# Inverse RMS of attention as a power on POOL, and lambda formed within the projections

### What does this kernel compute?

```python
xn = _layernorm(x, axis=-1)
...
energy = jnp.einsum('bqhad,bkhad->bahqk', qd, kd)
energy = jnp.where(causal, NEG, energy)
scores = jax.nn.softmax(energy / np.sqrt(D), axis=-1)
lam = (jnp.exp(jnp.sum(lq1 * lk1, -1)) - jnp.exp(jnp.sum(lq2 * lk2, -1)) + LAM_INIT)[None, :, None, None]
diff = scores[:, 0] - lam * scores[:, 1]
diff = jax.nn.softmax(jnp.where(causal, NEG, diff), axis=-1)
att = jnp.einsum('bhqv,bvhd->bqhd', diff, v)
att = att * jax.lax.rsqrt(jnp.mean(att * att, axis=-1, keepdims=True) + EPS) * rms_w
att = att * (1.0 - LAM_INIT)
...
x = x + (att.reshape(b, s, E) @ Wo) * silu(ffn(xn))
```

### What was edited?

The block `_lambda` goes. Its constants are loaded by `_front`'s SyncE under the semaphore `cload`, which TensorE and ScalarE wait for at their start and VectorE after the first tile's moments. The lambda inputs are loaded in `_project`, where `neglam` is formed between the units of the projection. In attention ScalarE's logarithm and exponential of the mean square go; VectorE scales the mean square in an operation of its own, and POOL raises it to the power -0.5, three steps after it squared.

```diff
@@ -98,6 +98,7 @@
     ones_rd = dt("ones_rd", [1, 128], F32, "ExternalInput")
     ones_cd = dt("ones_cd", [128, 1], F32, "ExternalInput")
     eps1d = dt("eps1d", [128, 1], F32, "ExternalInput")
+    half4d = dt("half4d", [128, 4], F32, "ExternalInput")
     onesd = dt("onesd", [128, 128], F32, "ExternalInput")
     idfd = dt("idfd", [128, 128], F32, "ExternalInput")
     out = dt("out", [T, E], F32, "ExternalOutput")
@@ -115,6 +116,7 @@
         neglam = sbuf("neglam", [128, 16], F32)
         rmsr_s = sbuf("rmsr_s", [128, 128], F32)
         thr = sbuf("thr", [128, 4], F32)
+        half4 = sbuf("half4", [128, 4], F32)
         wsu_s = sbuf("wsu_s", [1, 1], F32)
         wsd_s = sbuf("wsd_s", [1, 1], F32)
         combo = sbuf("combo", [1, 1], F32)
@@ -140,14 +142,15 @@
             xn = attT[:, :].rearrange("p (f t) -> p f t", f=16)
             pw = [alloc(pk, f"pw{i}", [128, 16, 256], BF16) for i in range(2)]
             xload = [sem(f"n_ld{i}") for i in range(3)]
+            cload, lload = sem("c_ld"), sem("l_ld")
             wload = [sem(f"p_wl{i}") for i in range(3)]
             with ExitStack() as px:
                 xt = [alloc(px, f"xt{i}", [128, 2048], F32) for i in range(3)]
-                _lambda(nc, sem, dve, locals())
                 _front(nc, sem, dve, locals())
             kg0 = alloc(pk, "kg0", [128, 2 * T], BF16)
             vg0 = alloc(pk, "vg0", [128, T], BF16)
             qh01 = [alloc(pk, f"qh{i}", [128, 2 * T], BF16) for i in range(2)]
+            laml = [alloc(pk, f"lam_l{i}", [128, 16], F32) for i in range(4)]
             _project(nc, sem, dve, locals())
             kg1 = pw[0][:, :, :].rearrange("p a b -> p (a b)")
             vg1 = pw[1][:, 0:8, :].rearrange("p a b -> p (a b)")
@@ -156,63 +159,6 @@
             _wo(nc, sem, dve, attT, locals())
         _ffn(nc, sem, dve, locals())
     return nc
-
-
-def _lambda(nc, sem, dve, g):
-    loaded, mul, mm, ex, sub, rep = (sem("l_" + n) for n in
-                                     ("ld", "mul", "mm", "ex", "sub", "rep"))
...
-        loads = [(g["tri_s"], g["trid"]), (g["h128b_s"], g["h128bd"]),
-                 (g["h128f_s"], g["h128fd"]), (g["idn_s"], g["idnd"]),
-                 (g["onr"], g["ones_rd"]), (g["onc"], g["ones_cd"]),
-                 (g["rmsr_s"], g["rmswd"]), (g["eps1_s"], g["eps1d"]),
-                 (g["ones_s"], g["onesd"]),
-                 (g["idf_s"], g["idfd"]), (g["nh128b_s"], g["nh128bd"])] + list(zip(l, g["lqk"]))
-        with nc.Block() as blk:
-            @blk.gpsimd
-            def _(e):
-                for t in range(3):
-                    e.dma_start(out=g["xt"][t][:, :],
-                                in_=g["x"][t * 128:(t + 1) * 128, :]).then_inc(g["xload"][t], 16)
-
-            @blk.sync
-            def _(e):
-                for d, s in loads:
-                    e.dma_start(out=d[:, :], in_=s[:, :]).then_inc(loaded, 16)
-
-            @blk.vector
-            def _(e):
-                e.wait_ge(loaded, 16 * len(loads))
-                e.tensor_mul(l[0][:, :], l[0][:, :], l[2][:, :])
-                e.tensor_mul(l[1][:, :], l[1][:, :], l[3][:, :]).then_inc(mul, 1)
-                e.wait_ge(ex, 1)
-                dve(e, e.tensor_sub(lamrow[:, :], row1[:, :], row2[:, :]))
-                e.tensor_scalar(lamrow[:, :], lamrow[:, :], float(LAM), -1.0, AO.add,
-                                AO.mult).then_inc(sub, 1)
-
-            @blk.tensor
-            def _(e):
-                e.wait_ge(loaded, 16 * len(loads))
-                e.wait_ge(mul, 1)
-                e.matmul(p0[0:1, 0:16], g["onc"][:, :], l[0][:, :], start=True, stop=True)
-                e.matmul(p1[0:1, 0:16], g["onc"][:, :], l[1][:, :],
-                         start=True, stop=True).then_inc(mm, 1)
-                e.wait_ge(sub, 1)
-                e.matmul(p2[:, 0:16], g["onr"][:, :], lamrow[:, :],
-                         start=True, stop=True).then_inc(mm, 1)
-
-            @blk.scalar
-            def _(e):
-                e.wait_ge(mm, 1)
-                e.activation(row1[:, :], p0[0:1, 0:16], AF.Exp)
-                e.activation(row2[:, :], p1[0:1, 0:16], AF.Exp).then_inc(ex, 1)
-                e.wait_ge(mm, 2)
-                e.copy(out=g["neglam"][:, :], in_=p2[:, 0:16]).then_inc(rep, 1)
 
 
 def _front(nc, sem, dve, g):
@@ -245,8 +191,9 @@
         with nc.Block() as blk:
             @blk.gpsimd
             def _(e):
-                for t in range(3, 16):
-                    e.wait_ge(xnd, t - 2)
+                for t in range(16):
+                    if t >= 3:
+                        e.wait_ge(xnd, t - 2)
                     e.dma_start(out=xt[t % 3][:, :],
                                 in_=x[t * 128:(t + 1) * 128, :]).then_inc(ld[t % 3], 16)
                     if t == 5:
@@ -261,6 +208,12 @@
 
             @blk.sync
             def _(e):
+                for n in ("eps1", "idn", "h128b", "nh128b", "idf", "ones", "h128f", "tri",
+                          "rmsr", "onr", "onc", "half4"):
+                    to = g[n + "_s"] if n + "_s" in g else g[n]
+                    src = {"rmsr": "rmswd", "onr": "ones_rd", "onc": "ones_cd"}.get(n, n + "d")
+                    e.dma_start(out=to[:, :], in_=g[src][:, :]).then_inc(g["cload"], 16)
+
                 def store_v(t):
                     e.wait_ge(ve, t + 1)
                     e.dma_start(out=v_h.rearrange("p (g k d) -> p g k d", g=KVH, k=16)[:, :, t, :],
@@ -324,6 +277,7 @@
                                              g["idn_s"][:, :])
                         op.then_inc(tp, 1)
 
+                e.wait_ge(g["cload"], 16 * 12)
                 for t in range(4):
                     turn(t)
                 hadamard(0, 0)
@@ -517,6 +473,7 @@
     wl = g["wload"]
     qst = [sem(f"p_qst{i}") for i in range(3)]
     tl = [sem(f"p_tl{i}") for i in range(3)]
+    lmul, lmm, lex, lsub = (sem("l_" + n) for n in ("mul", "mm", "ex", "sub"))
     reda, red, col, wmm, rt, wrep = (sem("w_" + n) for n in ("reda", "red", "col", "mm", "rt", "rep"))
     wkq, wffn, xn = g["wkq"], g["wffn"], g["xn"]
     qT_h, kT_h, ws = g["qT_h"], g["kT_h"], [g["wsu_s"], g["wsd_s"]]
@@ -533,6 +490,8 @@
         acc = sb("acc", [128, 64])
         cols = [sb("ucol", [128, 1]), sb("dcol", [128, 1])]
         rtmp = [sb("rtmpu", [1, 1]), sb("rtmpd", [1, 1])]
+        row1, row2, lamrow = sb("row1", [1, 16]), sb("row2", [1, 16]), sb("lamrow", [1, 16])
+        laml = g["laml"]
         psP = [ph.enter_context(nc.psum_tensor(f"psP{i}", [128, 512], F32)) for i in range(NP)]
         psM = ph.enter_context(nc.psum_tensor("psM", [128, 512], F32))
 
@@ -542,6 +501,8 @@
         with nc.Block() as blk:
             @blk.sync
             def _(e):
+                for l, d in zip(g["laml"], g["lqk"]):
+                    e.dma_start(out=l[:, :], in_=d[:, :]).then_inc(g["lload"], 16)
                 for c in range(2):
                     e.dma_start(out=ctab[c][:, :], in_=g["cd"][c][:, :]).then_inc(tab, 16)
                     e.dma_start(out=stab[c][:, :], in_=g["sd"][c][:, :]).then_inc(tab, 16)
@@ -594,7 +555,17 @@
                                       xn[:, ec, (i % 4) * 512:(i % 4 + 1) * 512],
                                       start=(ec == 0), stop=(ec == 15))
                     op.then_inc(mm, 1)
+                    if n == 60:
+                        e.wait_ge(lmul, 2)
+                        for k in range(2):
+                            e.matmul(psM[0:1, 16 + 16 * k:32 + 16 * k], g["onc"][:, :], laml[k][:, :],
+                                     start=True, stop=True).then_inc(lmm, 1)
+                    if n == 70:
+                        e.wait_ge(lsub, 1)
+                        e.matmul(psM[:, 48:64], g["onr"][:, :], lamrow[:, :],
+                                 start=True, stop=True).then_inc(lmm, 1)
                     if n == 148:
+                        e.wait_ge(wrep, 1)
                         e.wait_ge(col, 2)
                         for k in range(2):
                             e.matmul(psM[0:1, k:k + 1], g["onc"][:, :], cols[k][:, :],
@@ -621,6 +592,13 @@
                         e.wait_ge(rope, n - 2)
                     e.copy(out=Xs[b][0:64, :], in_=ps[64:128, :])
                     e.copy(out=Xs[b][64:128, :], in_=ps[0:64, :]).then_inc(sw, 1)
+                    if n == 64:
+                        e.wait_ge(lmm, 2)
+                        e.activation(row1[:, :], psM[0:1, 16:32], AF.Exp)
+                        e.activation(row2[:, :], psM[0:1, 32:48], AF.Exp).then_inc(lex, 1)
+                    if n == 74:
+                        e.wait_ge(lmm, 3)
+                        e.copy(out=g["neglam"][:, :], in_=psM[:, 48:64]).then_inc(wrep, 1)
                     if n == 156:
                         e.wait_ge(wmm, 5)
                         e.copy(out=g["thr"][:, 0:2], in_=psM[:, 4:6])
@@ -652,6 +630,16 @@
                         if nj % 2 == 0:
                             magnitude(nj)
```

(45 more changed lines are left out.)

### What did one profiled run look like?

The page is one execution under the profiler, slowest core; times in us unless marked ns, Lnnn a source line. Parts: engine busy times, 40 slices in busy tenths (PEclk is TensorE's granted clock), DMA queues, the critical chain, the costliest instruction groups (busy, mean ns, idle before and its releaser), DMA issues. The chain is left out here.

```text
span 3130.8 us, 44547 instructions; the slowest of 8 cores (3105.1 to 3130.8 us)
## 1 busy us (share of the span) xinstructions
PE 2621.2 (84%) x12992; PEld 1236.8 (40%) x12992; DVE 2059.2 (66%) x2945; ACT 1638.3 (52%) x3244; POOL 541.4 (17%) x673
## 2 busy tenths in 40 slices
PE   4876999999956666666666679979999999999998
PEld 2432444444423333333333334434443444444443
DVE  3774777777668887888887855515799646825820
ACT  3542444444379999999999931123333252053121
POOL 0000000000023332333332310000003301410423
PEclk9998999999967787787877789989999999999999
DMA  5512987877367778788788679942213522622444
GB/s 142 155 50 88 271 219 208 215 205 207 114 126 152 148 148 171 148 147 174 148 156 164 129 180 281 263 132 61 88 56 101 167 61 95 198 68 91 135 153 149
DMA packets 482399, 466.83 MB, mean 149 GB/s; under 512 B 342897, under 2 KB 384370, under 8 KB 464754
## 3 DMA queue, kind: packets, MB, share of 16 engines
q1 hardware_dynamic: 441762, 352.82, 43.7%
q0 software_dynamic: 40400, 111.16, 15.6%
HBM read 342.26 MB, written 73.40 MB: 133 GB/s over the span
## 5 line engine op out<-in xcount | busy, mean ns | idle before, releaser
L811 ACT ACTIVATE eb<-psE 128x1024 bf16<-128x1024 f32 (+7 forms) x768 | 608.7, 876 | 2.3 <-PE psE L779 1.9
L592 PE MATMUL psP<-attT,pw 128*128 128x512 bf16 x2560 | 555.4, 380 | 13.6 <-PEq L245 10.9
L1262 PE MATMUL psD<-dnw,K 128*128 128x512 fp8e4 x2048 | 453.6, 384 | 14.4 <-ACT gb L1323 8.7
L592 PEld LDWEIGHTS psP<-attT,pw 128*128 128x128 bf16 x2560 | 250.7, 98 | 317.3 <-issue 17.5
L1231 PE MATMUL psU<-fxq,upw 128*128 128x512 bf16 x1536 | 349.6, 381 | 17.7 <-DMA upw<-w_h 17.7
L822 ACT ACTIVATE P<-eb,R 128x128 bf16<-128x128 bf16 (+15 forms) x256 | 332.7, 1300 | 38.3 <-DMA PT<-P 34.2
L775 PE MATMUL psE<-kg,qh 128*128 128x512 bf16 (+3 forms) x640 | 221.6, 447 | 154.7 <-ACT eb L811 140.7
L775 PE MATMUL psE<-pw,qh 128*128 128x512 bf16 (+3 forms) x640 | 216.7, 437 | 151.5 <-ACT eb L811 150.3
L1262 PEld LDWEIGHTS psD<-dnw,K 128*128 128x128 bf16 x2048 | 202.4, 99 | 266.2 <-issue 33.1
L1411 POOL TENSOR_TENSOR gb<-gb,fsx 128x512 f32<-128x512 f32 x64 | 93.5, 1460 | 972.7 <-ACT gb L1323 951.8
L1323 ACT ACTIVATE gb<-psD,beta 128x512 f32<-128x512 f32 x64 | 44.0, 688 | 414.1 <-PE psD L1262 344.7
(11 more groups left out here) (170 smaller groups left out, 4215.9 us busy)
## 6 DMA issues: line engine op xcount, KB each, us to landing
w<-wffn SPq DMA_DIRECT2D x64, 1024.0 KB, 7.1
aw<-wffn POOLq DMA_DIRECT2D x64, 512.0 KB, 6.0
ow<-wffn SPq DMA_DIRECT2D x32, 1024.0 KB, 11.7
upw<-w_h SPq DMA_DIRECT2D x128, 256.0 KB, 2.6
dnw<-w_h SPq DMA_DIRECT2D x64, 512.0 KB, 4.6
pw<-wkq POOLq DMA_DIRECT2D x20, 1024.0 KB, 14.4
xt<-x POOLq DMA_DIRECT2D x16, 1024.0 KB, 5.6
qT_h<-qkst POOLq DMA_DIRECT2D x32, 512.0 KB, 5.1
```

The lines of the kernel that those rows point to most:

```text
L592: op = e.matmul(psP[n % NP][:, :], wst[u % 3][:, ec, (i // 4) * 128:(i // 4 + 1) * 128], xn[:, ec, (i % 4) * 512:(i % 4 + 1) * 512], start ...
L811: e.activation(eb[c][t % (4 - c)][:, b * 128:(b + nb) * 128], psE[u % 3][:, 0:nb * 128], AF.Exp, scale=ISQ, accum_out=Za[:, a:a + 1]).then ...
L1262: op = e.matmul(psD[i][:, :], K2[:, 8 * k8 + k, i * 128:(i + 1) * 128], dnw[n % 3][:, k, :], start=(k8 == 0 and k == 0), stop=(k8 == 3 and ...
```

### How long did it take before?

| | |
|---|---|
| time, median of 3 (lowest) | 3128.96 us (3126.19) |
| profiled execution: time, span of the core shown | 3132.32 us, 3130.8 us |
| PE busy over the span | 84% |
| ACT busy over the span; from 900 to 1800 us | 52%; 861.86 us |
| DVE busy from 900 to 1800 us | 734.92 us |
| POOL busy over the span; from 900 to 1800 us | 17%; 283.16 us |
| granted TensorE clock from 900 to 1800 us | 0.77 |
| ACT's idle time ahead of the second exponential that ends with a transposed P (L822) | 34.2 us |
| first three loads of x, longest time to landing | 17.6 us |

### What happened to the run time?

About level: a run takes 0.19% more time than it did.

The changed kernel took 3134.64 us (median of 22 runs, lowest 3128.37) against 3128.23 us (22 runs) of the kernel before. The ratio is 1.0019, with a 95% interval of 1.0012 to 1.0027: slower, by a fifth of a per cent, where 20 us less were forecast. Some executions of either kernel fall into a slower state, in which the cores of one die show a lower granted clock; the medians include them, the ratios here leave them out. The profiled execution took 3132.69 us, with a span of 3131.1 us on its slowest core; that of before took 3132.32 us, some 4 us above its own median. The two traces therefore show where time moved, but can't show all of the 6 us.

What follows compares the result with a forecast made beforehand. The prediction took TensorE to bound the projections and ScalarE attention. From 3129 us it took 10 us for the front and 10 us for attention, with a little back for POOL's delays: 3110 us, range 3088 to 3132.

Steps and rivals of the forecast that it cites:

- the lead of the start: Front, ahead of the projections: without lambda's own block, the first Hadamard products come 10 us earlier.
- ScalarE's relief: Attention: dropping 64 logarithms and 64 exponentials frees 128 x 0.09 = 12 us on ScalarE, 10 us counted as gained.
- in attention ScalarE sets the pace: Attention: ScalarE, busy 385.43 us of 400, was taken as the limit, against VectorE's 330.43.
- the new operation: Attention: one more small VectorE operation in a chain, some 0.35 us for each of 64 groups.
- The power on POOL: Attention: POOL, busy 125.45 us of 400, can take 64 powers of 128x4, assumed 1 to 2 us each.
- The forecast danger: Attention: powers of 8 us or more delay diagonal masks, ScalarE starves some 90 us, 3200 us; slower by over 2%: 0.05.
- Nothing behind it gives that back: Behind the front: the 10 us lead is kept, since the projections are TensorE alone, 200.00 us busy of 200.

### Why was the prediction wrong?

The prediction said 3110 us, within 3088 to 3132, by 10 us saved at the start and 10 us in attention. The kernel took 3134.64 us, above that range and 0.19% more than before.

**Main cause: an operation added to VectorE's chain, which paces attention.** The change needs the mean square scaled, and does it in a VectorE operation of its own. It looks like this in the changed kernel's timeline:

```profile
1357.93 0.68 DVE L864 TENSOR_REDUCE ms<-sqb 128x4 f32<-128x512 f32 x1
...
1358.72 0.16 DVE L865 TENSOR_TENSOR ms<-ms,zz 128x4 f32<-128x4 f32 x1
...
1358.99 0.17 DVE L866 TENSOR_SCALAR ms<-ms 128x4 f32<-128x4 f32 x1
1359.09 0.16 DVE L829 TENSOR_TENSOR Zs<-Za 128x2 f32<-128x2 f32 x1
...
1359.36 0.17 DVE L831 RECIPROCAL R<-Zs 128x2 f32<-128x2 f32 x1
```

The scaling (L866) takes 0.17 us and starts 0.11 us after the addition that it waits for; over 64 groups that is 11 us busy and 7 us of waits. With that operation alone taken out of the loop of the changed kernel, attention shrank by 10.4 us, from 932.4 to 922.0, and the kernel became 0.24% faster than before (ratio 0.9976, 0.9965 to 0.9987). With it alone put into the kernel before, attention grew by 12.1 us and the kernel became 0.42% slower. By the timed runs that is some 13 us either way, half of the 25 us between the forecast and the measured time; without it the change would have been a gain of some 7 us (0.24% of 3128), to about 3121 us. The other half is smaller gains than forecast: the lead of the start, and ScalarE's relief.

**The step that failed: "in attention ScalarE sets the pace".** It was read from busy time, 385 us of 400 for ScalarE against 330 for VectorE. But VectorE's busy time leaves out the gaps in its chain. Over attention, as the mean of the 8 cores before the change, its longer gaps held 70 us of waits for its own last result (48 us ahead of the pair sum alone, which waits for the product that VectorE itself has just made). For other engines it waited only 23 us of 926, 20.5 of them for ScalarE. ScalarE waited 32 us for others, 26 of them for transposed P and 4 for VectorE. So 330 against 385 us busy hid two engines that are closely matched, with VectorE, if either, the fuller one. The prediction priced the new operation at 0.35 us a group (0.28 measured, as 0.17 us busy and 0.11 of wait), and then counted it as free.

**ScalarE's relief: the amount was right, its worth wasn't.** The prediction freed 128 times 0.09 = 12 us and counted 10 of them as gained. On each core of before, a logarithm or exponential set the instruction behind it back by 0.09 to 0.10 us, some 12 us in all; that is the time freed. (The 33 us of busy time that the prediction set beside it are those of 54 logarithms and 54 exponentials; all 128 show 38 us.) Waits ahead of the second exponential rose from 32.0 to 47.5 us (mean of the cores), which eats it up. Most of the rise sits at one tile of each head, the last and longest, where the wait grew from 4.9 to 21.4 us over the 16 heads; at the other tiles it fell by 1 us. (The kernel with only lambda and the constants changed had 10.2 us there with attention as before, so some 5 us of this are no effect of the change.) A reading that no run isolated is that ScalarE turns there to the short tiles of the next head and catches up with VectorE. Two runs price the relief. With the root on POOL and no scaling on VectorE attention took 922.0 us, against 926.1 with ScalarE's logarithm and exponential kept: 4.1 us gained of 12. With neither scaling nor power, the root left out, it took 929.7 us in a trace of another chip, against 926.6 before: no gain.

**The power on POOL: price right, no loss from one.** It was guessed at 1 to 2 us with no row behind it, so that it came out is luck. The trace has (duration in ns min/median/max, first and last start):

```profile
L924 POOL TENSOR_TENSOR rsb<-ms,half x64: 1016/1037/1633, 917.5 to 1830.3; 128x4 f32<-128x4 f32 x64
```

Masks delayed by the powers were the rival explanation of the loss. With one power a group VectorE waited 3.3 us in all for a masked diagonal; with a second one it waited 27.7 us, and attention grew by 7.2 us. Leaving the only one out, with the scaling gone too, made attention no shorter. The forecast danger, masks queued behind powers of 8 us, is real as a mechanism, but a power takes an eighth of that.

**The start: direction right, size off.** The prediction had the constants in by 13 us and a lead of 10 us. The first tile's statistics did begin near the 9 us that it said (10.4), but the last of twelve constants landed at 18.3 us, and the front's first Hadamard product came 7.6 us early (44.1 against 51.7 us, median of the cores). Of that, 5.7 us reached attention in the changed kernel, and 3.2 us in a run with the lambda part alone. "Nothing behind it gives that back" was too strong: the projections took 1.4 and 3.1 us longer in these two traces. One visible piece is TensorE's one wait for VectorE there, at VectorE's first products with the rotary tables: on core 3 it took 3.2 us before, 4.4 in the changed kernel and 6.3 in the run with the lambda part alone; these tables are now loaded behind lambda's four inputs, though that order was not tested by itself.

**The sum.** Between the two traces the start gives 5.7 us, attention takes 5.8 and its tail 1.7. That is 1.8 us longer up to the output projection; from there to the end the changed kernel is 1.4 us shorter in this pair (1290.6 against 1292.0 us, mean of the cores). Single executions differ by more than that (the profiled one of before took 4 us more than its median), so the traces show what moved, and only the many timed runs show the 0.19%.

### What carries over to other kernels?

Before work is moved off the engine that looks fullest, look at how long each engine waits for the others, and count the gaps in which it waits for its own last result as its own work; here that showed an engine with 330 us busy of 400 to be as full as one with 385. Moving work to an idle engine is worth only what the operations left behind on the others don't cost: fold a constant factor into something that is scaled already, rather than give it an instruction in a chain. An engine with idle time can still have deadlines: here the first microsecond ahead of one cost nothing that was seen, and the second cost 7 us over the stage.

### What did the runs show of the hardware?

Two things were not expected. First, a VectorE operation that overlaps one of POOL's can take over three times as long. In the changed kernel's timeline (core 3), the same operation on a single column, first alone and then beside POOL's squares:

```profile
1353.07 0.22 DVE L832 SCALAR_TENSOR_TENSOR cf<-R,neglam,Za 128x1 f32<-128x1 f32 x1
...
1355.45 1.04 POOL L905 TENSOR_TENSOR sqb<-araw 128x512 f32<-128x512 f32 x1 [3.93 <-DVE araw L857]
...
1355.76 0.75 DVE L832 SCALAR_TENSOR_TENSOR cf<-R,neglam,Za 128x1 f32<-128x1 f32 x1
```

It took 0.22 us alone and 0.75 us beside the squares, and ended with them. Over attention, VectorE's operations that overlap the 64 squares were 37 to 38 us longer in all than the shortest tenth of their own form, in both kernels. The Trainium skill, "SBUF — State Buffer", section "Who interferes with whom", says that a VectorE instruction with two SBUF inputs contends with a POOL instruction that reads SBUF, and that the port pair which the two share is an exclusive lock. The row above agrees: the operation has two SBUF inputs and ended 0.02 us after the squares. Which operation meets which depends on the phase of the engines; what that is worth in attention was not isolated.

Second, a short ScalarE instruction is cheaper than its row says. A logarithm of 128x4 shows 0.20 us, and 0.31 as the mean over the stage, but the next instruction starts 0.09 to 0.10 us behind it.
